# A two-layer transformer block: the projection stage with whole-width query tiles, LayerNorm two batches ahead, and work moved between engines

## The edit

- The query channels are reordered, so that the first tile holds the first half of every head and the second tile the second half. Both tiles of a batch become one tile of 128 x 1024. The rotation of a tile then needs no operation across partitions: two full products per tile on DVE, and the sum and difference of the two tiles on POOL. In layer 1 POOL also adds for the keys.
- Split, square and scale to unit length work on the 1024-wide tile; in layer 1 the two query tiles share one set of head sums, one inverse and one spread.
- The LayerNorm has two banks and two buffers. In round b, centre and square are those of batch b+2, while variance, scale and shift are those of b+1. Between the wide products on PE stand the small ones.
- In layer 1 the inverse length is taken on DVE as the reciprocal of the bounded sum of squares, and ACT takes the root while it widens it.
- Most removed lines are left out of the diff; they stand in the listing of the kernel before.
- Stores: one descriptor writes a part to several row groups; the DRAM copy of the layer 0 queries has all 32 heads in one array, and the loads of the attention phase follow that.

```diff
-PAIRS6 = [(0, 0), (0, 1), (1, 0), (1, 1), (0, 2), (2, 0)]
+PAIRS6 = [(0, 0), (0, 1), (0, 2), (1, 0), (1, 1), (2, 0)]
+RUNS = [(0, 3), (3, 5), (5, 6)]
...
+        shape = [[P, DT, S], [KV, S]]
+        rot = [[sb(pre + f"rot_{x}{u}", shape[t]) for t, x in enumerate("qk")] for u in range(2)]
+        rot_sin = [sb(pre + f"rot_sin_{x}", shape[t]) for t, x in enumerate("qk")]
+        rest = [sb(pre + f"rest_{x}", shape[t]) for t, x in enumerate("qk")]
+        parts = [[sb(pre + f"parts_{x}{u}", [shape[t][0], PARTS] + shape[t][1:], BF16) for t, x in enumerate("qk")]
+                 for u in range(2)]
...
+        norm = Norm(k, pre + "ln", sb, ps, L.n, SA, CA, RING)
...
+        def add_k(eng, b, u):
+            eng.wait_ge(s_xread, 2 * b + 2)
+            eng.tensor_tensor(rot[u][1][:, :], rot[u][1][:, :], rot_sin[1][:, :], ALU.add).then_inc(s_rot[1], 1)
...
+                def store_q(b, u):
+                    sp.wait_ge(s_p3, 2 * b + 3)
+                    src, done = parts[u][0], s_out[u][0]
+                    if unit:
+                        sp.dma_start(qs[ds(b, 1), :, :, :, :].rearrange("o p (t d) h n -> (o d h) (p t) n", t=DT),
+                                     src[:, :, :, :].rearrange("r p t n -> r (p t) n")).then_inc(done, 16)
+                        return
+                    to = qs[ds(b, 1), :, :, :].rearrange("o (r t d) h n -> t (o d h) r n", t=DT, d=L.HD // DT)
+                    for part, (lo, hi) in enumerate(RUNS):
+                        if hi - lo == 1:
+                            sp.dma_start(qs[ds(b, 1), lo * L.HD:hi * L.HD, :, :].rearrange("o (t d) h n -> (o d h) t n", t=DT),
+                                         src[:, part, :, :]).then_inc(done, 16)
+                            continue
+                        for t in range(DT):
+                            one = src[:, part, t, :].rearrange("p (o n) -> p o n", o=1).broadcast_to([P, hi - lo, S])
+                            sp.dma_start(to[t, :, lo:hi, :], one).then_inc(done, 16)
...
+                def product_q(b, u, t):
+                    if t == 0:
+                        pe.wait_ge(norm.s_h, b + 1)
+                        wait(pe, s_xread, 2 * b - 1)
                     for c in range(DT):
...
+                        mm = pe.matmul(ps_x[0][:, t, :], wq[:, c, t * P:(t + 1) * P], h[:, u, c, :],
+                                       start=(c == 0), stop=(c == DT - 1))
+                    mm.then_inc(s_x if t else s_first, 1)
+                def product_kv(b, u):
+                    wait(pe, s_xread, 2 * b)
+                    wait(pe, s_vT, b)
+                    for c in range(DT):
+                        mm = pe.matmul(ps_x[1][:, :], wkv[:, c, :], h[:, u, c, :], start=(c == 0), stop=(c == DT - 1))
+                    mm.then_inc(s_x, 1)
...
+                def head_sums(b, t):
+                    pe.wait_ge(s_sq, 2 * b + t + 1)
+                    wait(pe, s_unit, 2 * (b - 1) + t + 1)
                     for q in range(QT):
...
+                        dst, tile = ps_n[t][:, q * HEADS[t]:(q + 1) * HEADS[t]], slice(q * P, (q + 1) * P)
+                        if t == 0:
+                            for c in range(DT):
+                                mm = pe.matmul(dst, sq[0][:, c, tile], head_of[0][:, 0:HEADS[0]],
+                                               start=(c == 0), stop=(c == DT - 1))
...
+                def one(b, u, _):
+                    if exists(b):
+                        product_q(b, u, 0)
+                    if exists(b + 1):
+                        norm.pe_var(pe, b + 1, 1 - u)
+                    if exists(b):
+                        product_q(b, u, 1)
+                    if unit and exists(b - 1):
+                        over_rows(b - 1, 0)
+                    if exists(b + 1):
+                        norm.pe_spread(pe, b + 1, 1 - u)
+                    if exists(b + 2):
+                        norm.pe_mean(pe, b + 2, u)
+                    if exists(b - 1):
+                        if unit:
+                            head_sums(b - 1, 1)
+                        turn_v(b - 1)
+                    if exists(b):
+                        product_kv(b, u)
+                        if unit:
+                            head_sums(b, 0)
+                    if unit and exists(b - 1):
+                        over_rows(b - 1, 1)
+                norm.pe_mean(pe, 0, 0)
+                norm.pe_mean(pe, 1, 1)
+                norm.pe_var(pe, 0, 0)
+                norm.pe_spread(pe, 0, 0)
...
+                def turn_q(b, u, t):
+                    if t == 0:
+                        dve.wait_ge(s_first, b + 1)
+                        wait(dve, s_rest, 2 * b - 3)
+                        wait(dve, s_rot[0], b)
+                    else:
+                        dve.wait_ge(s_x, 2 * b + 1)
+                    dve.tensor_tensor(rot[u][0][:, t, :], ps_x[0][:, t, :], cos[0][:, :], ALU.mult)
+                    last = dve.tensor_tensor(rot_sin[0][:, t, :], ps_x[0][:, t, :], sin[0][:, :], ALU.mult)
+                    if t:
+                        last.then_inc(s_xread, 1)
...
+                def invert(b, t):
+                    n = 2 * b + t
+                    dve.wait_ge(s_sum, n + 1)
+                    dve.tensor_scalar(bounded[t][:, :], ps_n[t][:, 0:QT * HEADS[t]], 1e-24, None,
+                                      ALU.max).then_inc(s_bounded, 1)
+                    dve.wait_ge(s_bounded, n + 1)
+                    wait(dve, s_wide, n - 1)
+                    dve.reciprocal(inv[t][:, :], bounded[t][:, :]).then_inc(s_inv, 1)
+                def to_unit(b, u, t):
+                    dve.wait_ge(s_over, 2 * b + t + 1)
+                    if t == 0:
+                        last = dve.scalar_tensor_tensor(out=rot[u][0][:, :, :], in0=rot[u][0][:, :, :],
+                                                        scalar=temp[:, 0:1], in1=over_tiles(ps_n[0][:, :]),
                                                         op0=ALU.mult, op1=ALU.mult)
                     else:
...
+                        last = dve.tensor_tensor(rot[u][1][:, :], rot[u][1][:, :], ps_n[1][0:KV, :], ALU.mult)
                     last.then_inc(s_unit, 1)
...
+                def one(b, u, _):
+                    if exists(b):
+                        turn_q(b, u, 0)
+                    if exists(b + 1):
+                        norm.dve_invert(dve, b + 1)
+                    if exists(b):
+                        turn_q(b, u, 1)
+                    if unit and exists(b - 1):
+                        to_unit(b - 1, 1 - u, 0)
+                    if exists(b + 1):
+                        norm.dve_scale(dve, b + 1, 1 - u)
+                    if exists(b + 2):
+                        norm.dve_centre(dve, b + 2, u)
+                    if unit and exists(b - 1):
+                        invert(b - 1, 1)
+                    if exists(b):
+                        turn_k(b, u)
+                        if not unit:
+                            add_k(dve, b, u)
+                        else:
+                            invert(b, 0)
+                    if unit and exists(b - 1):
+                        to_unit(b - 1, 1 - u, 1)
...
+                def spread_inverse(b, t):
+                    n, heads, r = 2 * b + t, HEADS[t], ROWS_T[t]
+                    act.wait_ge(s_inv, n + 1)
+                    wait(act, s_over, n - 1)
+                    src = inv[t][:, :].rearrange("p (q o e) -> p q o e", q=QT, o=1).broadcast_to([P, QT, r // heads, heads])
+                    act.activation(inv_rows[t][:, :].rearrange("p (q d e) -> p q d e", q=QT, d=r // heads), src,
+                                   ACT.Sqrt).then_inc(s_wide, 1)
...
+                def one_unit(b, u):
+                    if exists(b - 1):
+                        keep_vT(b - 1)
+                        square(b - 1, 1 - u, 1)
+                    if exists(b - 2):
+                        slot_free(b, u, 1, 2)
+                        split(b - 2, u, 1)
+                    if exists(b + 1):
+                        norm.act_std(act, b + 1, 1 - u)
+                    if exists(b - 2):
+                        split2(b - 2, u, 1)
+                    if exists(b - 1):
+                        slot_free(b, u, 0, 1)
+                        split(b - 1, 1 - u, 0)
+                    if exists(b):
+                        square(b, u, 0)
+                    if exists(b + 1):
+                        shift(b + 1, 1 - u)
+                    if exists(b - 1):
+                        pad_v(b - 1, 1 - u, before(b, u, 1))
+                        spread_inverse(b - 1, 1)
+                    if exists(b + 2):
+                        norm.act_square(act, b + 2, u)
+                    if exists(b - 1):
+                        split2(b - 1, 1 - u, 0)
+                    if exists(b):
+                        spread_inverse(b, 0)
+                def one(b, u, _):
+                    if unit:
```

(108 more changed lines are left out.)

277 lines of the change are left out of this document (94 added, 183 removed).

## The program it belongs to

```python
h = _layernorm(x, axis=-1) * (1 + ca) + sa
Q = (x @ Wq.T).reshape(b, s, H, D)          # x is h here; K and V in the same way
Q = _apply_rope(Q, cos, sin)                # x * cos + _rotate_half(x) * sin
K = _apply_rope(K, cos, sin)
# layer 1 only:
q = q / jnp.linalg.norm(q, axis=-1, keepdims=True).clip(1e-12) * qk_temp[None]
k = k / jnp.linalg.norm(k, axis=-1, keepdims=True).clip(1e-12)
```

## Baseline

| | |
|---|---|
| median of three runs | 3013.96 us |
| the profiled execution, its time | 3013.69 us |
| its span | 3011.9 us |
| PE busy | 2394.3 us, 79% |
| DVE busy | 1561.2 us, 52% |
| ACT busy | 1273.8 us, 42% |
| POOL busy | 778.2 us, 26% |
| granted PE clock, mean of the span | 0.888 |
| DMA | 215.47 MB, mean 72 GB/s |

### One profiled run, no edit

How to read it: one execution, slowest core, us unless ns; L and a number is a source line. 1 busy time by engine, 2 the same in 40 slices (tenths; PEclk the granted TensorE clock), 3 DMA queues, 4 the chain that set the end, 5 groups by cost and what they waited for, 6 DMA issues and landing times. The chain is left out here.

```text
span 3011.9 us, 51244 instructions
## 1 busy us (share of the span) xinstructions
PE 2394.3 (79%) x16627; PEld 1602.8 (53%) x16656; DVE 1561.2 (52%) x1977; ACT 1273.8 (42%) x2309; POOL 778.2 (26%) x1029
## 2 busy tenths in 40 slices
PE   6758888888887699998847545479699699999971
PEld 4421222222223377775635434357577599999971
DVE  2548888888884433326737601043243355555544
ACT  1326888888883244333410034312344343443420
POOL 1330000000000222222320000000372266656646
PEclk9778999999999799998868767796699799999985
DMA  3441111111112100001258576623020222222214
GB/s 136 116 144 44 58 59 59 59 59 59 59 59 88 43 1 0 0 20 34 60 95 106 66 107 109 108 95 147 31 77 35 84 74 72 76 76 73 73 54 146
DMA packets 150650, 215.47 MB, mean 72 GB/s; under 512 B 27592, under 2 KB 108520, under 8 KB 145896
## 3 DMA queue, kind: packets, MB, share of 16 engines
q1 hardware_dynamic: 144384, 197.01, 25.6%
q0 software_dynamic: 6144, 16.79, 1.8%
HBM read 123.40 MB, written 89.52 MB: 71 GB/s over the span
## 5 line engine op out<-in xcount | busy, mean ns | idle before, releaser
L1158 DVE TENSOR_REDUCE att_top<-att_ps_m 128x2 f32<-128x1024 f32 x512 | 602.9, 1220 | 110.6 <-PE att_ps_m L997 110.6
L1132 ACT ACTIVATE att_prob<-att_ps_s 128x512 f32<-128x512 f32 x1024 | 528.6, 603 | 106.7 <-PE att_ps_s L1013 106.6
L1013 PE MATMUL att_ps_s<-att_qx,att_kx 51*128 51x512 bf16 x1024 | 293.1, 381 | 79.7 <-ACT att_prob L1132 79.6
L2166 POOL TENSOR_TENSOR exp_hid_low<-exp_hid,exp_hid_high 128x256 fp32r<-128x256 f32 x320 | 242.6, 778 | 208.1 <-DVE exp_hid_high L2203 208.1
L1024 PE MATMUL att_ps_o<-att_prob,att_v 128*32 128x512 f32 x2048 | 273.6, 606 | 0.1
L2203 DVE CAST exp_hid_high<-exp_hid 128x256 fp32r<-128x256 f32 x320 | 189.9, 610 | 96.5 <-ACT exp_hid L2136 95.4
L997 PE MATMUL att_ps_m<-att_kx,att_qx 48*128 48x512 bf16 x1024 | 201.1, 389 | 24.1 <-DMA att_v<-v_rows 17.1
L1013 PEld LDWEIGHTS att_ps_s<-att_qx,att_kx 51*128 51x128 bf16 x1024 | 78.7, 94 | 244.7 <-ACT att_prob L1132 210.8
L125 PE MATMUL exp_ps_h<-exp_x_low,exp_w_high 128*128 128x256 f32 x640 | 183.1, 286 | 0.0
L126 PE MATMUL exp_ps_h<-exp_x_high,exp_w_low 128*128 128x256 f32 x640 | 183.0, 286 | 0.0
L127 PE MATMUL exp_ps_h<-exp_x_high,exp_w_high 128*128 128x256 f32 x640 | 182.9, 286 | 0.0
(11 more groups left out here) (276 smaller groups left out, 5359.3 us busy)
## 6 DMA issues: line engine op xcount, KB each, us to landing
o_rows<-att_o SPq DMA_DIRECT2D x96, 256.0 KB, 2.1
q_parts<-prj_parts SPq DMA_DIRECT2D x144, 128.0 KB, 1.9
exp_w<-in_exp_w SPq DMA_DIRECT2D x16, 1024.0 KB
att_qx<-q_parts SPq DMA_DIRECT2D x128, 96.0 KB
max_qx<-q_parts SPq DMA_DIRECT2D x48, 256.0 KB
att_qx<-q_parts SPq DMA_DIRECT2D x48, 256.0 KB
expert_rows<-row_zero SPq DMA_DIRECT2D x42, 256.0 KB, 3.1
exp_rows<-expert_rows SPq DMA_DIRECT2D x42, 256.0 KB
```

Of the source, the lines that this page charges most:

```text
L1013: pe.matmul(ps_s[bank(kt, i)][:, :], kx[u][lo:lo + ROWS_S, kt * P:(kt + 1) * P], qx[u][lo:lo + ROWS_S, jj, :], start=True, stop=True).then ...
L1132: act.activation(prob[:, kt % 2, HEADS[h], :], ps_s[bank(kt, h)][:, :], ACT.Exp, scale=SCALE).then_inc(s_prob, 1)
L1158: dve.tensor_reduce(top[w][:, :, m:m + 1], ps_m[m % RING][:, :, :], AX.X, ALU.max).then_inc(s_top, 1)
L2166: pool.tensor_tensor(hid2[v][1][:, f, :], hid[f % KEEP][:, :], hid2[v][0][:, f, :].bitcast(FP32), ALU.subtract).then_inc(s_hid_low, 1)
```

## A guess before measuring

It took layer 0 as bound by the LayerNorm chain, then PE's work plus an allowance, and layer 1 by PE. 3014 - 72 + 7 gave about 2949 us; it predicted 2948 us, range 2915 to 2985 us.

## Timing with the edit

Run time went down by 3.1%.

The kernel takes 2917.72 us after the change (median; 2916.43 to 2920.16), and the kernel before, run beside it, 3014.36 us. The ratio is 0.969, with a 95% interval of 0.966 to 0.972: 97 us less. The span of the profiled execution went from 3011.9 to 2914.6 us.

A forecast was written before the change was run, and what follows sets the result against it.

The forecast's parts named there:

- the chain from the mean to the shift: Layer 0 round: mean, centre, square, variance, root, inverse, spread, scale, shift, next product; PE idles 3.36 us for the shift.
- a round falls to 13.5 us in layer 0 and 17 us in layer 1: Rounds of both layers, from 19.66 and 19.80 us; eight rounds each, saving about 50 and 22 us.
- The 6 us per round: Layer 0: the saving in each of eight rounds, down to 13.5 us, about 50 us in all.
- one spread and idle time: Layer 1, PE nearly full: the change takes only these from PE, 2.8 us less per round, eight times.
- PE's share: PE work left per round at the full clock: about 11.5 us in layer 0, about 15.5 us in layer 1.
- an allowance of 2 us in layer 0: Layer 0 round taken as 13.5 us, over PE's 11.5 us, somewhat more at clock 0.79, and POOL's 11.6 us.
- one of 1.5 us in layer 1: Layer 1 round taken as 17 us, over PE groups of about 15.5 us at the full clock.
- POOL's exchange with ACT: Layer 0 round: POOL's eight 512-wide operations take 9.2 us, with this exchange about 11.6 us.
- 7 us for longer tiles: Added cost of longer tiles, a second LayerNorm ahead and one more round behind: some 4 us layer 0, 3 us layer 1.
- The stores: DMA share, 0.45 before at 128 GB/s, becomes about 0.66 at a round of 13.5 us, which still fits.
- The way to the slower side: Both layers: one wait per round through POOL, ACT and shift; rounds 21 us, about 3035 us; slower by over 0.5%: 0.04.

## Afterwards

### Why the time came out as it did

**The main cause.** The LayerNorm of the next batch no longer holds up PE in the middle of a round, and without these waits PE was granted its full clock. In layer 0 a round went from 20.0 to 10.8 us: 5.3 us of waits (for the square and the shift) went, and the same 44 products took 10.25 us at a granted clock of 1.00 instead of 14.2 us at 0.80. With the look-ahead put back to one batch and all else of the change kept, the kernel took 2998.9 us, so 12 of 97 us were left; with the look-ahead alone put into the old kernel it took 2955.9 us, and layer 0's phase already gained 49.7 of its 62.2 us.

**Layer 1 needs both halves.** There the look-ahead alone gained 4.2 us, no more than the 4 us by which one phase differed between kernels with the same code in it, and everything but the look-ahead gained nothing (0.8 us longer); together they gained 38.7 us. PE had waits on two chains, the square of LayerNorm and, as soon as that was cut, the inverse length of the heads (1.5 us per round). The change puts both a round away from their readers, and PE then has no wait at all: 59.60 us busy of 59.60. With a single wait of 1.28 us per round put back, a round went from 14.9 to 17.4 us and the clock from 1.00 to 0.93, in the slowest of four executions; the fastest, at 2914.95 us, lost nothing. Of the other half, the adds on POOL are not what layer 1 needs: with them back on DVE its round stayed at 14.9 us. How much the one shared spread and the inverse taken as a reciprocal give was not tried alone. The clock is at one of two levels, 1.2 or 2.4 GHz: four query products take 1.88 us at the upper and some 3.7 us at the lower. The Trainium skill, page "TensorE: Matmul & The Clock Gate", section "A second HAM failure mode: psum-queue depth-cycling", tells of a kernel whose short, frequent idles of PE between groups of products let the clock swing between its two levels, at a cost in throughput. The run with the wait put back agrees: its clock was 0.88 in a round of 18.38 us and 1.00 in the next, of 16.27 us.

**The prediction, step by step.** It said that the chain from the mean to the shift sets layer 0's round and that PE sets it once the chain is cut. Both held: the waits for square and shift, 29.3 us in five rounds before, are gone, and PE is busy 95% of the rounds. It said that a round falls to 13.5 us in layer 0 and 17 us in layer 1, for 50 and 22 us in all. This is the step that failed, by its size: the rounds took 10.8 and 14.9 us, for 65 and 36 us over the seven rounds from the first to the last query product. So 97 us came where 66 were forecast, and 2917.7 us lies in the range of 2915 to 2985 us only near its end: the width of the range held the number, not the sum. The 6 us per round that it took off in layer 0 are hardly more than the waits alone (5.3 us), as its allowance ate up most of what the same products gained by the higher clock (3.9 us). In layer 1 it named one spread and idle time: they are 1.05 and 2.0 of the 5.3 us that went, and the other 2.2 us, the same products at 1.00 instead of 0.88, it did not name. Two terms of the rounds were mis-sized.

- PE's share was summed from durations of about 2 us per wide group, 11.5 us in layer 0 and 15.5 us in layer 1. The groups overlap: one starts 1.71 us after the one before it, although its row says 1.88 us. Measured were 10.25 and 14.9 us.
- On top stood an allowance of 2 us in layer 0, for the clock at 0.79 and for POOL's exchange with ACT, and one of 1.5 us in layer 1, for which no reason was given. But the low clock was found in rounds with 5.9 us of waits, which the same forecast took away; it rose to 1.00. And POOL was busy 9.0 us of a 10.8 us round, with no wait of PE on it; no run shows the 11.6 us that were put down for POOL with its exchange with ACT, and the round is shorter than that.

It also allowed 7 us for longer tiles, a second LayerNorm ahead of the loop and one more round behind it. What was lost is the tail behind the last query product: 3.7 us in layer 0 and 0.7 us in layer 1. The starts were 0.7 and 3.0 us shorter, so the ends cost under 1 us together. The stores were to fit, at a DMA share of 0.66; they fit at 0.79, as the rounds were shorter still.

The way to the slower side, one wait per round through POOL's adds, ACT's splits and the shift, with rounds of 21 us, did not come. The adds on POOL even shorten layer 0: with them back on DVE its phase took 23.9 us longer, as DVE's adds stretched from 0.69 to 2.25 us beside POOL's wide operations and stood ahead of the scale. In layer 1 the same move gains nothing: without it the phase took 177.1 instead of 182.8 us at the same round, and the difference, found at the ends of the phase, is little more than the spread of 4 us.

**What stays open.** Which idle of PE lowers the clock is not settled. In the old kernel with the look-ahead alone, layer 0 had two waits per round, 1.1 and 0.8 us on average, and kept 1.00; in the old kernel with its waits filled by unread products, layer 1 had waits of 0.3 us at most and still ran at 0.92; with one wait of 1.28 us put back in every round of layer 1, one round ran at 1.00 and two at 0.88. The order of small and wide products is not the answer: with all small ones of a layer 1 round standing together the clock stayed at 1.00.

### What to carry to other kernels

When PE is idle for a few us in each round, price the removal of the waits with the products at the duration they have in rows at the full clock, not at the mean clock of the stretch, and take start-to-start times rather than durations. Look for the wait that comes second: in layer 1 cutting one chain only uncovered the next, and either half of the change alone was worth 4 us or nothing, where both gave 39. In layer 0 an add moved from DVE to GpSimd was worth what stood behind it on DVE, not its own time of 0.69 us. And where a kernel's clock swings, one profile shows one draw: kernels with the same code in layer 0 ended that phase 4 us apart.

### What the hardware showed that was not expected

- One wait of 1.28 us, put back into each round of 14.9 us, cost 2.5 us per round on average, but 1.35 us in a round that kept the clock of 1.00 and 3.5 us in one at 0.88.
- A DVE add with both inputs in SBUF, 0.69 us alone, took 2.25 us beside one GpSimd operation, when the adds were back on DVE. The smaller add of the keys, 0.68 us alone in that kernel, took 4.81 us in the kernel after, in the last round of layer 0, where GpSimd operations came one behind the other:

```profile
132.30 2.12 POOL L732 TENSOR_TENSOR prj_parts_q<-prj_rest_q,prj_parts_q 128x1024 bf16<-128x1024 f32 x1
...
132.59 4.81 DVE L353 TENSOR_TENSOR prj_rot_k<-prj_rot_k,prj_rot_sin_k 64x512 f32<-64x512 f32 x1
134.38 1.26 POOL L741 TENSOR_TENSOR prj_rot_q<-prj_rot_q,prj_rot_sin_q 128x512 f32<-128x512 f32 x1
135.59 1.26 POOL L742 TENSOR_TENSOR prj_rot_q<-prj_rot_q,prj_rot_sin_q 128x512 f32<-128x512 f32 x1
136.81 1.60 POOL L735 TENSOR_TENSOR prj_parts_k<-prj_rest_k,prj_parts_k 64x512 bf16<-64x512 f32 x1
```

DVE started at 132.59 us and ended at 137.40 us, 0.55 us after the third GpSimd operation: it was not let in between them. The fourth GpSimd operation, which takes 1.15 us elsewhere (its median over 16), took 1.60 us.
